# DLRM tower on one core: the first pair's indices loaded as one row and repeated over the partitions by TensorE, first matmuls on zeros

## What was changed

Before, the indices of the first pair of tables came by one DMA of 512 KB that reads 1,024 indices for each of 128 partitions. Now ScalarE's queue loads one row of 1,024 indices (4 KB) to partition 0, VectorE turns it into fp32 in two halves, TensorE multiplies each half by a row of ones (contraction over one partition, 512 columns, into banks 6 and 7), and ScalarE copies the two banks into `ids_bc`. The first one-hot matrix is made in two halves, one for each table. The small operands lie in rows of `gram_sb`, which the Gram stage fills later. The 11 first matmuls read a row of zeros that VectorE writes, and no longer wait for GpSimd's identity matrix; the first transpose waits for that instead. The order of the rest is as before.

```diff
+ID_ROWS, FP_ROWS, ONES_ROW, ZERO_ROW = slice(0, 8), slice(8, 16), 16, 17
...
+        ids_row = gram_sb[0:1, ID_ROWS, :].bitcast(I32)
+        ids_fp = gram_sb[0:1, FP_ROWS, :].rearrange("p r b -> p (r b)")
...
     TensorE, lookup(g, c):
-                pe.wait_ge(s_one_hot, CHUNK_BASE[g] + c + 1)
+                if g == 0 and c == 0:
+                    pe.wait_ge(s_first_one_hot, 1)
+                else:
+                    pe.wait_ge(s_one_hot, CHUNK_BASE[g] + c + 1)
                 for e in range(len(ONE_HOT_GROUPS[g])):
+                    if g == 0 and c == 0 and e == 1:
+                        pe.wait_ge(s_one_hot, 1)
...
     TensorE, transpose(q):
+                if q == 0:
+                    pe.wait_ge(s_ident, 2)
                 pe.wait_ge(s_rows[q], 16 * len(slots))
...
-            pe.wait_ge(s_ident, 2)
+            pe.wait_ge(s_ones, 2)
             for _ in range(WARM_UP):
 
-                pe.matmul(bank[3][:, 0:P], lhsT=ident[:, :], rhs=ident[:, :], start=True, stop=True)
+                pe.matmul(bank[3][:, 0:P], lhsT=gram_sb[:, ZERO_ROW, :], rhs=gram_sb[:, ZERO_ROW, :], start=True, stop=True)
+            for e in range(len(ONE_HOT_GROUPS[0])):
+
+                pe.wait_ge(s_ids_fp, e + 1)
+                pe.matmul(bank[6 + e][:, :], lhsT=gram_sb[0:1, ONES_ROW, :], rhs=ids_fp[:, e * B:(e + 1) * B],
+                          start=True, stop=True).then_inc(s_ids_ps, 1)
...
     ScalarE, the head of its program:
+            act.dma_start(ids_row, ids_cols[0:1, 0:IDS_BASE[1]].rearrange("p (r b) -> p r b", b=P)).then_inc(s_ids_row, 16)
             act.dma_start(ids_sb[:, IDS_AT[1]:], ids_rows[:, IDS_AT[1]:]).then_inc(s_ids_rest, 16)
-            act.dma_start(ids_bc[:, 0:IDS_BASE[1]], ids_cols[:, 0:IDS_BASE[1]],
-                          max_dma_last_dim=PACKET).then_inc(s_ids_bc[0], 16)
+            for e in range(len(ONE_HOT_GROUPS[0])):
+                act.wait_ge(s_ids_ps, e + 1)
+                act.activation(ids_bc[:, e * B:(e + 1) * B].bitcast(F32), bank[6 + e][:, :], ACT.Copy).then_inc(s_ids_bc[0], 1)
             split_hi(0)
...
     VectorE:
+            def make_first_one_hots(c):
+
+                ids_of = ids_bc[:, 0:IDS_BASE[1]].bitcast(F32)
+                place = row_no[CHUNKS[0]][:, c:c + 1]
+                if c > 0:
+                    dve.tensor_scalar(one_hots(0, c, 0, 2), ids_of, place, None, ALU.is_equal).then_inc(s_one_hot, 1)
+                    return
+                dve.wait_ge(s_ids_bc[0], 1)
+                dve.tensor_scalar(one_hots(0, 0, 0), ids_of[:, 0:B], place, None,
+                                  ALU.is_equal).then_inc(s_first_one_hot, 1)
+                dve.wait_ge(s_ids_bc[0], 2)
+                dve.tensor_scalar(one_hots(0, 0, 1), ids_of[:, B:2 * B], place, None, ALU.is_equal).then_inc(s_one_hot, 1)
...
+            dve.memset(gram_sb[:, ZERO_ROW, :], 0.0).then_inc(s_ones, 1)
+            dve.memset(gram_sb[0:1, ONES_ROW, :], 1.0).then_inc(s_ones, 1)
+            dve.wait_ge(s_ids_row, 16)
+            for e in range(len(ONE_HOT_GROUPS[0])):
+                rows = slice(e * B // P, (e + 1) * B // P)
+                dve.tensor_copy(gram_sb[0:1, FP_ROWS, :][:, rows, :], ids_row[:, rows, :]).then_inc(s_ids_fp, 1)
             dve.wait_ge(s_row_no, len(row_no))
```

More of the change, by code:

```diff
@@ L154, in program @@
         s_ids_bc = [sem(f"s_ids_bc{g}") for g in range(GROUPS)]
+        s_ids_row = sem("s_ids_row")
+        s_ones = sem("s_ones")
+        s_ids_fp = sem("s_ids_fp")
+        s_ids_ps = sem("s_ids_ps")
+        s_first_one_hot = sem("s_first_one_hot")
         s_weights = sem("s_weights")
@@ L511, in split_lo @@
                                   ALU.subtract).then_inc(s_lo, 1)
+            def make_first_one_hots(c):
[9 more added lines that the diff above has]
+                dve.tensor_scalar(one_hots(0, 0, 1), ids_of[:, B:2 * B], place, None, ALU.is_equal).then_inc(s_one_hot, 1)
             def make_one_hot(g, c):
                 n = CHUNK_BASE[g] + c
-                if c == 0:
+                if g > 0 and c == 0:
                     dve.wait_ge(s_ids_bc[g], 16)
@@ L520, in make_one_hot @@
                     dve.wait_ge(s_one_hot_used, n - OH_RING + 1)
+                if g == 0:
+                    make_first_one_hots(c)
+                    return
                 tabs = len(ONE_HOT_GROUPS[g])
```

## What the kernel has to compute

```python
e = stack([tbl_f[ids[:, f]] for f in range(26)], axis=1)        # (512, 26, 128)
x = concatenate([r_bottom_output[:, None, :], e], axis=1)       # (512, 27, 128)
z = einsum('bfd,bgd->bfg', x, x)[:, TRIU_I, TRIU_J]             # 351 products per sample
h = concatenate([z, r_bottom_output], axis=1)                   # (512, 479)
h = maximum(h @ W_top1 + b_top1, 0)                             # 479 -> 512
h = maximum(h @ W_top2 + b_top2, 0)                             # 512 -> 256
y = h @ W_top3                                                  # 256 -> 1
```

## The kernel as it stood

| | |
|---|---|
| time before, median of 3 runs | 109.07 us (108.1 to 109.23) |
| the profiled execution: its own time, and its span from first to last instruction | 109.92 us, 108.1 us |
| mean granted TensorE clock | 0.997 |
| TensorE matmul busy | 96.3 us (89%) |
| VectorE, ScalarE, GpSimd busy | 66.4, 54.7, 60.4 us |
| DMA | 18.48 MB, mean 171 GB/s |

### Profiler output for the unedited kernel

The page is one execution under the profiler, slowest core; times in us unless marked ns, Lnnn a source line. Parts: engine busy times, 40 slices in busy tenths (PEclk is TensorE's granted clock), DMA queues, the critical chain, the costliest instruction groups (busy, mean ns, idle before and its releaser), DMA issues.

```text
span 108.1 us, 3343 instructions
## 1 busy us (share of the span) xinstructions
PE 96.3 (89%) x1472; PEld 79.4 (73%) x1472; DVE 66.4 (61%) x104; ACT 54.7 (51%) x68; POOL 60.4 (56%) x66
## 2 busy tenths in 40 slices
PE   4959999999999999999969997999996994994990
PEld 4934888888788888888758896888786862992870
DVE  0059999999999899989948612046154213733022
ACT  3024369938957939942826358038464822520020
POOL 3778777777777777778777777777730000000000
PEclk9999999999999999999999999999999999999998
DMA  1999999996897982149952287433841671090100
GB/s 21 275 364 368 373 287 355 301 333 191 237 363 230 377 314 70 49 119 272 322 166 55 53 104 151 113 85 78 167 116 51 82 100 42 20 164 24 45 0 1
DMA packets 11167, 18.48 MB, mean 171 GB/s; under 512 B 2375, under 2 KB 5367, under 8 KB 11025
## 3 DMA queue, kind: packets, MB, share of 16 engines
q1 hardware_dynamic: 8569, 13.37, 44.7%
q0 software_dynamic: 1856, 3.80, 11.9%
q10 hardware_dynamic: 727, 1.09, 3.4%
HBM read 16.49 MB, written 1.77 MB: 169 GB/s over the span
## 4 chain that ended last, share of the span: by engine, by line
PE 63%; DMA 16%; POOL 9%; issue 6%; DVE 3%; ACT 1%; ACTq 0%; DVEq 0%
PE bank L331 32%; POOL rows_sb L306 9%; PE bank L365 8%; PE bank L396 7%; PE bank L411 5%; PE bank L343 5%; DMA rows_sb<-tbl,ids_sb 5%; DMA ids_bc<-ids_cols 5%; DMA gram_dump<-gram_sb 4%; PE bank L327 3%; DMA z<-gram_dump 2%; PE bank L388 2%; DVE gram_sb L531 1%; DVE one_hot L522 1%; ACT h_sb L480 1%
## 5 line engine op out<-in xcount | busy, mean ns | idle before, releaser
L306 POOL DMA_INDIRECT rows_sb<-tbl,ids_sb x58 | 59.5, 1026 | 18.7 <-issue 17.1
L522 DVE TENSOR_SCALAR one_hot<-ids_bc,row_no 128x1024 fp32r<-128x1024 int32 (+1 forms) x52 | 36.5, 747 | 9.4 <-DMA ids_bc<-ids_cols 6.3
L331 PE MATMUL bank<-one_hot,hi 128*128 128x512 f32 (+1 forms) x100 | 40.0, 400 | 0.1
L331 PE MATMUL bank<-one_hot,lo 128*128 128x512 f32 (+1 forms) x100 | 38.3, 383 | 0.0
L450 ACT ACTIVATE feat<-bank 128x512 f32<-128x512 f32 (+1 forms) x16 | 18.0, 1127 | 8.9 <-PE bank L343 8.8
L331 PEld LDWEIGHTS bank<-one_hot,hi 128*128 128x128 f32 x100 | 18.8, 188 | 4.0 <-DVE one_hot L522 0.4
L331 PEld LDWEIGHTS bank<-one_hot,lo 128*128 128x128 f32 x100 | 18.8, 188 | 3.5 <-issue 0.2
L531 DVE COPY gram_sb<-bank 32x432 f32<-32x432 f32 (+2 forms) x18 | 9.9, 550 | 17.2 <-PE bank L365 16.7
L435 ACT ACTIVATE hi<-raw 128x1024 fp32r<-128x1024 f32 (+2 forms) x13 | 13.1, 1047 | 8.4 <-DMA raw<-tbl 8.4
L458 ACT ACTIVATE gram_sb<-bank 32x432 f32<-32x432 f32 (+2 forms) x18 | 8.7, 484 | 15.1 <-PE bank L365 12.7
L365 PEld LDWEIGHTS bank<-feat 128*27 128x27 f32 x1024 | 10.7, 104 | 7.0 <-issue 5.8
(11 more groups left out here) (19 smaller groups left out, 30.2 us busy)
## 6 DMA issues: line engine op xcount, KB each, us to landing
raw<-tbl SPq DMA_DIRECT2D x12, 256.0 KB, 5.8
raw<-tbl SPq DMA_DIRECT2D x8, 320.0 KB, 5.3
ids_bc<-ids_cols SPq DMA_DIRECT2D x4, 512.0 KB, 4.7
gram_dump<-gram_sb SPq DMA_DIRECT2D x7, 216.0 KB, 3.9
raw<-tbl SPq DMA_DIRECT2D x8, 128.0 KB, 4.3
rows_sb<-tbl,ids_sb POOLq DMA_INDIRECT x58, 4.7
w1p_sb<-w_pairs SPq DMA_DIRECT2D x1, 756.0 KB
ids_bc<-ids_cols ACTq DMA_DIRECT2D x1, 512.0 KB, 4.9
```

The source lines that it names most:

```text
L306: pool.indirect_dma_start(out=rows_sb[:, q % ROWS_RING, k, :], out_offset=None, in_=tables[GATHERED[s]][:, :], in_offset=bass.IndirectOffs ...
L331: last = pe.matmul(oh_bank[g % 2][e][:, OH_FROM[g]:], lhsT=part[:, g % 2, col:col + D], rhs=one_hots(g, c, e), start=(c == 0 and part is h ...
L522: dve.tensor_scalar(one_hots(g, c, 0, tabs), ids_bc[:, IDS_BASE[g]:IDS_BASE[g + 1]], row_no[CHUNKS[g]][:, c:c + 1], None, ALU.is_equal).th ...
```

## A guess before measuring

The prediction took GpSimd's back-to-back gathers, which TensorE catches up with, as the bound: +0.3 us at the start, -0.3 us of the wait at batch 8, 0 at the end, so 109.0 us, range 108.1 to 109.8.

## Timing with the edit

The edit cost 2.2% of the run time.

| | before | after |
|---|---|---|
| device time, median of 6 | 109.15 us (108.1 to 114.67) | 112.91 us (110.89 to 115.42) |
| ratio after / before | | 1.0223, 95% interval 1.0145 to 1.0301 |
| the profiled execution: own time, span | 109.92, 108.1 us | 110.93, 109.1 us |
| mean granted TensorE clock of the profiled execution | 0.997 | 0.982 |

The change made the kernel 2.2% slower by the ratio, which leaves out the three longest executions after (the medians of all six stand 3.4% apart). The mean granted clock of the six executions was 0.982, 0.985, 0.955, 0.969, 0.969 and 0.983, with times of 110.93, 112.4, 115.42, 113.41, 113.65 and 110.89 us: the three at 0.969 or less are the three longest.

A forecast was written before the change was run, and what follows sets the result against it.

The forecast's parts named there:

- the late start: At the first lookup on TensorE: it starts near 7.45 us, 0.3 us later than before.
- what follows them: Between first matmuls and first lookup: product to 6.3 us, ScalarE's copy to 7.0, half a one-hot to 7.35.
- the waits further down: TensorE's waits for gathered rows, 0.98 us at batch 8 and 0.56 at batch 11, where start changes are absorbed.
- the 0.98 us wait for the gathered rows of batch 8: TensorE at 55.5 us: this wait takes up a 0.3 us late start wholly and 1.1 us nearly.
- slow products: Products with ones at the start: at the first matmuls' slow rate, the start is about 1.1 us late.
- an earlier start would bring nothing: At TensorE's first half: whatever the start gains becomes a longer wait for the gathers at batches 8 and 11.
- the strongest case on the other side: Start about a microsecond earlier, loads ahead, gathered rows sooner: 107.9 us; chance 0.17 of faster by over 1%.

## Looking back

### Why the prediction was wrong

It said 109.0 us, in a range of 108.1 to 109.8, and most likely no change; the kernel became 2.2% slower (ratio 1.0223; the medians of all executions are 112.91 and 109.15 us).

**The main cause: the products over one partition do not hold TensorE's clock.** The two products with ones, which repeat the indices over the partitions, contract over a single partition. Behind them the granted clock dropped to 0.50 (1.2 GHz) from 9.6 to 13.0 us, and the first eight lookup records took 5.37 us in place of 3.67. With the same products contracted over all 128 partitions (the other 127 are zeros) and the rest of the change in place, the records took 3.67 us, the clock was 0.995 or more in 8 of 10 executions, and the kernel stood at 1.0017 of the time before (0.9943 to 1.0091). With thin products the clock was 0.985 or less in all ten executions that had 11 first matmuls (six of the changed kernel, four with ones in place of the zeros). When the first lookup starts does not tell the two apart: at 7.71 us, behind thin products and a wait of 0.52 us, the clock fell; at 7.78 us, behind wide ones and a wait of 0.51, it did not. The Trainium skill, "TensorE: Matmul & The Clock Gate", Part 1, says of the clock gate that it has two levels, 1.2 and 2.4 GHz, and that an activity monitor sets it by how busy the array has been. The trace agrees on the two levels (readings of 1.00 and 0.50). It adds that a busy time in the profile does not tell whether the clock will be kept: TensorE read as busy for 3.08 of the 3.6 us before the fall.

**The products' own time, and where they stand: the late start was sized too small.** The prediction let the first matmuls start near 1.0 us and end at 5.4, and the first lookup start 0.3 us late. They started at 1.18, took 5.06 us and ended at 6.24; the lookup started at 8.67, 1.52 us late. Some 0.8 us of the difference are the first matmuls: the prediction took 0.20 us for a record from the trace before, a mean over a slow part and a fast part, and when TensorE speeds up shifts from one execution to the next. In four traces with 11 such matmuls on constants they took 4.09 to 5.06 us. The rest lies in what follows them (product, ScalarE's copy, half a one-hot): 2.50 us, where the prediction had 2.05.

**The step that failed** is that the waits further down would take up the whole loss: the prediction let the 0.98 us wait for the gathered rows of batch 8 cover a start 0.3 us late, or 1.1 at most, and put nothing against the speed of the work behind the start. It weighed slow products, but had the lookups behind them run at the speed of before, and gave no reason. The runs showed a second term there: the first eight lookup records took 1.70 us longer. With the 1.52 us of the late start that is 3.22 us, against 1.54 us in the two waits for gathered rows (batches 8 and 11), and the last of these two batches was transposed 1.57 us late.

That such waits take up a late start held, as far as they reach: in a kernel whose only change was one more VectorE instruction ahead of the first one-hot, a first lookup 0.99 us late left batch 11 at 66.32 us, where it was 66.41. But their length is not fixed: with the indices loaded as before and only the first matmuls on zeros, the two waits were 0.24 and 0.36 us, where the trace that the prediction read had 0.98 and 0.56.

**That an earlier start would bring nothing was not tested.** No run had its lookups done earlier to speak of. With wide products and 4 first matmuls the first record of the lookups started 0.68 us earlier than before, but the eight together were done only 0.09 us earlier, and that kernel was slower (ratio 1.0223, 1.0049 to 1.0397) by waits in the Gram stage. So the strongest case on the other side that the prediction named, faster by an early start, did not come up: products behind the 11 first matmuls start only when these are done.

**The zeros, VectorE's casts and ScalarE's copies are innocent.** With the first matmuls on zeros alone, indices loaded as before, the ratio was 1.0021 (0.9935 to 1.0107). With ones in place of the zeros in the changed kernel the clock fell all the same (112.6 us). The casts and copies were there with the wide products too, at 1.0017.

What stays open. The two profiled executions are only 1.0 us apart (spans of 108.1 and 109.1 us), so the traces account for under half of the 2.2%; where the others lost more cannot be seen. A mean clock of 0.969 or 0.955 means two or three times the loss at half clock that the profile shows, and why some executions fall again is not known. The kernel before has a fall in some executions too (4 of 17 on one chip had 0.985 or less, 5 of 7 on another), and so has the one with zeros alone (4 of 10). Three traces have a fall late in the kernel, each behind a stop of TensorE of 1.86 to 2.21 us in the Gram stage. That thin products are to the clock just what idleness is was tried and not settled.

### What to carry to other kernels

When TensorE is used to repeat a row over the partitions, the width of the contraction is part of the price: pad the product to all 128 partitions, with ones in the stationary operand and zeros in the other rows of the moving one, which costs no TensorE time (1.88 us here, against 1.98 for one partition), or put it where a low clock behind it hurts nobody. Before you count on a slack further down, add up everything that the change can lose ahead of it, the speed of the work behind the change included, and read the slack from more than one trace (1.54 and 0.60 us here). And when a short term rests on the mean of a group that runs partly before and partly after TensorE speeds up, give it the range of both rates.

### What the runs showed of the hardware

- Loading one row of weights takes as long as loading 128: 0.18 us for the 1x128 operand of the products, 0.19 us for a 128x128 one. "TensorE: Matmul & The Clock Gate", Part 2, "LDWEIGHTS (loading the stationary operand)" of the Trainium skill, says the load's time goes by columns, not by the contraction; the traces agree.
- The granted clock reads 1.00 at the start of every trace here, also where the durations say half speed: with 4 first matmuls the thin products' four records took 3.78 us under a reading of 1.00, and 1.98 us in the changed kernel. Durations of a known record are the better witness there.
- TensorE stops for up to 2.2 us in the midst of runs of small Gram matmuls, with no semaphore in question. The places go with the instruction stream: the late stops come 31 and 34 matmuls before the end of a fill in both kernels with 4 first matmuls, 48 in the changed kernel and the one with wide products, 5 and 43 in the kernel before and the one with a VectorE instruction more. With 7 fewer first matmuls the sum went from 1.7 to 5.1 us (thin products) and from 2.0 to 5.0 us (wide ones). The Trainium skill, "Runtime: NRT & Kernel Launch", section "Instruction fetch mechanics", says that the instruction memory is refilled in blocks of 16 KiB, 256 instructions, by a DMA queue of its own, and that the cost of a boundary is mostly hidden. The profile's instruction queue shows 11 packets of 0.18 MB in all, which is 16 KB each. The traces tie the stops to it: in all eight, each of the 24 stops ends 2.2 to 2.9 us after a packet of this queue. The packets are 3.3 us or more apart, so that is no accident of many packets. That the stops are waits for such refills fits, though no run changed the refills alone; if so, 1.7 to 5.1 us of them in a kernel are not hidden.
